# Value rows of an attention kernel made in their final order by fp32 products on 32-column strips, without a trip through DRAM

## What was changed

B is now made directly in the mixed order. Each block of 128 rows of B is four fp32 products of 32 columns (`vT` is the stationary side, `wout` with 512 columns the moving one), one for each group of 32 partitions of a PSUM bank. There are 11 blocks and 48 products in all: in one block the four groups straddle two heads and take two accumulated products each, on columns copied out beside zeros, and the last two blocks hold the remainder columns, which GpSimd picks. ACT and DVE split the blocks into `B_hi` and `B_lo` straight from PSUM. The store to `value_rows`, the loads to `B_rows` and the splits of `wout` and `vT` are gone. The values come ahead of the scores of tile 0, the first four weight chunks ahead of the scores of tile 1, the products of B between the scores of tiles 1 and 2; the chunks 4 to 7 move behind the attention of tile 0, and 8 to 11 behind that of tile 1. The orders of ACT, DVE, POOL and SP follow, and some buffers change places.

```diff
-            def values_out(heads):
-                for n in range(2 * heads[0], 2 * heads[-1] + 2):
-                    h, cols = n // 2, slice((n % 2) * HALF, (n % 2 + 1) * HALF)
-                    if n >= len(B_BANKS):
-                        te.wait_ge((staged_even, staged_odd)[n % 2], (n - len(B_BANKS)) // 2 + 1)
-                    last = three_passes(B_BANKS[n % len(B_BANKS)][0:HALF, :], (vT_hi[:, h, cols], vT_lo[:, h, cols]),
-                                        (wout_hi[:, h, :], wout_lo[:, h, :]), True, True)
-                    last.then_inc(B_done, 1)
+            def values_out(c):
+
+                bank = B_BANKS[c % len(B_BANKS)]
+                if c >= len(B_BANKS):
+                    n = c - len(B_BANKS)
+                    te.wait_ge(B_ready, n + 1)
+                for q in range(4):
+                    h = 2 * q if c < SPLIT else 2 * q + 1
+                    if c == SPLIT:
+                        cols = picked[:, q, 0, :]
+                    elif c < FULL:
+                        at = c * Q - (h % 2) * J
+                        cols = vT[:, h, at:at + Q]
+                    else:
+                        cols = picked[:, q, 2 + c - FULL, :]
+                    rows = bank[q * Q:(q + 1) * Q, :]
+                    last = te.matmul(rows, cols, wout[:, 2 * q if c == SPLIT else h, :], start=True, stop=c != SPLIT)
+                if c == SPLIT:
+                    for q in range(4):
+                        last = te.matmul(bank[q * Q:(q + 1) * Q, :], picked[:, q, 1, :], wout[:, 2 * q + 1, :],
+                                         start=False, stop=True)
+                last.then_inc(B_done, 1)
...
-            te.wait_ge(A_ready, 3 * DC)
-            scores(0)
-            turn_x(1)
-
-
             te.wait_ge(wv_loaded, 16)
             te.wait_ge(ctxT_ready, 1)
             for b, (h0, h1) in enumerate(HEAD_BANKS):
+                if b:
+                    te.wait_ge(A_ready, 3 * (DC - 1) + b)
...
-            te.wait_ge(wout_ready, 4)
+            te.wait_ge(A_ready, 3 * DC)
+            scores(0)
+            turn_x(1)
             te.wait_ge(vT_ready, 3)
-            values_out(range(0, HEADS))
-            te.wait_ge(staged_even, HEADS)
-            te.wait_ge(staged_odd, HEADS)
             turn_weights(range(0, 4))
             scores(1)
+            te.wait_ge(wout_loaded, 16)
+            te.wait_ge(picked_ready, 1)
+            te.wait_ge(W_ready, 4)
+            for c in range(BLOCKS):
+                values_out(c)
+            scores(2)
+            attend(0)
             turn_weights(range(4, 8))
-            scores(2)
-            turn_weights(range(8, 12))
-            attend(0)
             scores(3)
             attend(1)
+            turn_weights(range(8, 12))
             turns(te, step)
...
             def values_hi(c):
-                if c == 0:
-                    act_e.wait_ge(B_loaded, VALUE_LOADS)
-                    act_e.wait_ge(xn_ready, 5)
+                act_e.wait_ge(B_done, c + 1)
+                bank = B_BANKS[c % len(B_BANKS)]
                 if c < FULL:
-                    copy(B_hi[:, c, :], B_rows[:, c, :]).then_inc(B_hi_ready, 1)
-                elif c == FULL:
-                    copy(B_packed[:, 0, :], B_rows[:, FULL, :]).then_inc(packed_ready, 1)
+                    copy(B_hi[:, c, :], bank[:]).then_inc(B_hi_ready, 1)
                 else:
-                    copy(packed_high[:], B_rows[:, FULL + 1, :]).then_inc(packed_hi_ready, 1)
+                    copy(B_packed[:, 0, :], bank[:]).then_inc(packed_ready, 1)
...
             def values_lo(c):
                 dve.wait_ge(B_hi_ready, c + 1)
-                low_part(B_lo[:, c, :], B_rows[:, c, :], B_hi[:, c, :]).then_inc(B_even_ready, 1)
+                low_part(B_lo[:, c, :], B_BANKS[c % len(B_BANKS)][:], B_hi[:, c, :]).then_inc(B_ready, 1)
...
-            store_values((0, 1, 2))
-            load_bias()
+            store_x(3)
             hand_probs(0)
-            load_values(0)
-            store_values((3, 4))
-            load_values(1)
-            store_values((5, 6))
-            load_values(2)
-            store_values((7,))
-            store_x(3)
-            load_values(3)
             hand_x(3)
```

More of the change, by code:

```diff
@@ L56, in xattn_ffn @@
     HIGH_ROWS = ONE1 + 1 - (FULL + 1) * Q
-    HALF = J // 2
-    assert J == 2 * HALF and HALF <= P
+    SPLIT = J // Q
+    FIRST = J - SPLIT * Q
+    assert 0 < FIRST < Q and Q - REST < REST
     P_GROUPS = [(0, 4), (4, 8), (8, BLOCKS)]
@@ L69, in xattn_ffn @@
     x2_dram = nc.dram_tensor("x2_rows", (TILES * P, D), F32, kind="Internal").ap()
-    values_dram = nc.dram_tensor("value_rows", (HJ, D), F32, kind="Internal").ap()
     with ExitStack() as stack:
@@ L93, in xattn_ffn @@
         B_hi = sb("B_hi", [P, FULL, D], F32R)
[L94 to L97, removed]
+        B_lo = sb("B_lo", [P, FULL, D], F32R)
+        B_packed = sb("B_packed", [P, 2, D], F32R)
         at_ffn_weights = cursor[0]
@@ L164, in xattn_ffn @@
                  "r": sb("raw_wr", [P, DC, D], at=at_raw + size_of([P, DC, D])),
-                 "v": sb("raw_wv", [P, DC, D], at=at_x2)}
+                 "v": sb("raw_wv", [P, DC, D], at=at_act)}
         at = at_B
@@ L174, in xattn_ffn @@
         wk = sb("wk", [P, CC, inner], at=at)
-        x_early = sb("x_early", [P, D], at=at)
         at += size_of([P, CC, inner])
@@ L178, in xattn_ffn @@
         assert at + size_of([P, CC, inner]) <= at_ffn_weights
-        vT_hi = sb("vT_hi", [P, HEADS, J], F32R, at=at_pT)
-        vT_lo = sb("vT_lo", [P, HEADS, J], F32R, at=at_pT_rows)
-        staged = [sb(f"staged{h}", [P, 2, D], at=at_ffn_weights + h * size_of([P, 2, D])) for h in range(HEADS)]
+        vT = sb("vT", [P, HEADS, J], at=at_pT)
+        picked = sb("picked", [P, 4, 4, Q], at=at_pT_rows)
+        bias_rows = sb("bias_rows", [P, D], at=at_pT_rows + size_of([P, 4, 4, Q]))
+        x_early = sb("x_early", [P, D], at=at_x2 + 3 * size_of([P, D]))
         wout = sb("wout", [P, HEADS, D], at=at_mix)
-        wout_lo = sb("wout_lo", [P, HEADS, D], F32R, at=at_mix)
-        wout_hi = sb("wout_hi", [P, HEADS, D], F32R, at=at_mix + size_of([P, HEADS, D]))
-        assert at_mix + 2 * size_of([P, HEADS, D]) <= at_xn2T + size_of([P, DC, 2 * P + 1])
+        assert at_mix + size_of([P, HEADS, D]) <= at_act
         ctxT = sb("ctxT", [P, CC, J], at=at_probs_handed)
         ctxT_keys = sb("ctxT_keys", [P, CC, J], at=at_probs_handed + size_of([P, CC, J]))
-        packed_high = sb("packed_high", [P, D], F32R, at=at_mix)
-        packed_part = sb("packed_part", [P, D], at=at_mix + size_of([P, D]))
+        packed_high = sb("packed_high", [P, D], F32R, at=at_gate)
+        packed_part = sb("packed_part", [P, D], at=at_gate + size_of([P, D]))
+        packed_rows = sb("packed_rows", [P, D], at=at_xn2T)
         def bank(name):
@@ L222, in xattn_ffn @@
         wqT_even_ready, wqT_odd_ready = sem("wqT_even_ready"), sem("wqT_odd_ready")
-        wout_hi_ready, wout_ready = sem("wout_hi_ready"), sem("wout_ready")
         A_done, A_hi_ready, A_ready = sem("A_done"), sem("A_hi_ready"), sem("A_ready")
[L225 to L231, removed]
+        values_done, vT_ready = sem("values_done"), sem("vT_ready")
+        picked_cleared, picked_ready, bias_cleared, bias_loaded = (
+            sem("picked_cleared"), sem("picked_ready"), sem("bias_cleared"), sem("bias_loaded"))
+        B_done, B_hi_ready, B_ready = sem("B_done"), sem("B_hi_ready"), sem("B_ready")
+        packed_rows_ready, packed_hi_ready, packed_lo_ready, packed_part_ready, packed_ready = (
+            sem("packed_rows_ready"), sem("packed_hi_ready"), sem("packed_lo_ready"), sem("packed_part_ready"),
+            sem("packed_ready"))
         W_turned, W_hi_ready, W_ready = sem("W_turned"), sem("W_hi_ready"), sem("W_ready")
@@ L308, in xattn_ffn @@
         W_BANKS = [T[0], T[1], T[2], XB]
-        VALUE_LOADS = 16 * (5 * 4 + 2)
         block = stack.enter_context(nc.Block())
@@ L337, in _ @@
             load_rows(raw_w["r"], W_r, ffn_loaded["r"])
-            sp.wait_ge(keys_done, 3)
             sp.dma_start(x_early[:], xt[4 * P:5 * P, :]).then_inc(early_loaded, 16)
@@ L345, in load_bias @@
             def load_bias():
-                sp.wait_ge(B_cleared, 1)
+                sp.wait_ge(bias_cleared, 1)
                 bias = bout.rearrange("(a d) -> a d", a=1)
                 for row in (ONE1 % Q, ONE2 % Q):
[L349 to L368, removed]
+                    sp.dma_start(bias_rows[row:row + 1, :], bias).then_inc(bias_loaded, 16)
             def store_x(t):
@@ L446, in step @@
                     hand_probs(t + 2)
+            load_bias()
             store_x(2)
@@ L451, in _ @@
             store_probs(0)
-            store_values((0, 1, 2))
-            load_bias()
+            store_x(3)
             hand_probs(0)
-            load_values(0)
-            store_values((3, 4))
-            load_values(1)
-            store_values((5, 6))
```

(191 more changed lines are left out.)

## The program it belongs to

```python
def reference(x, ctx, Wq, Wk, Wv, Wout, bout, W_r, W_k, W_v, mu_r, mu_k):
    # x: 2 x 2048 x 512, ctx: 2 x 77 x 384, 8 heads of 128
    h = layernorm(x)
    q, k, v = heads(h @ Wq), heads(ctx @ Wk), heads(ctx @ Wv)   # k, v: 154 keys, of both batches
    sim = q @ k.T * 128 ** -0.5
    m = mean(sim, axis=-1)
    attn = softmax((sim - m) * 1.5 + m)
    x = x + merge(attn @ v) @ Wout + bout
    h = layernorm(x)
    prev = shifted_by_one_row(h)
    hr, hk = mu_r * h + (1 - mu_r) * prev, mu_k * h + (1 - mu_k) * prev
    return x + sigmoid(hr @ W_r.T) * (square(relu(hk @ W_k.T)) @ W_v.T)
```

## Where the time went without the edit

| what | us |
|---|---|
| median of three runs | 798.74 |
| the profiled execution, its own time | 798.89 |
| its span in the profile | 797.1 |
| TensorE (PE) busy in the span | 754.3 |
| PE busy in 0 to 20 us | 14.55 |
| PE busy in 20 to 40, 40 to 60 | 18.83, 17.30 |
| PE busy in 60 to 80, 80 to 100 | 9.47, 16.77 |
| PE busy in 100 to 120, 120 to 140 | 16.00, 13.24 |
| PE busy in 140 to 160 | 20.00 |
| PE busy in 200 to 400 (granted clock 1.00) | 200.00 |
| PE busy in 750 to 797 | 38.19 |

### Profiler output for the unedited kernel

How to read it: one execution, slowest core, us unless ns; L and a number is a source line. 1 busy time by engine, 2 the same in 40 slices (tenths; PEclk the granted TensorE clock), 3 DMA queues, 4 the chain that set the end, 5 groups by cost and what they waited for, 6 DMA issues and landing times.

```text
span 797.1 us, 13508 instructions
## 1 busy us (share of the span) xinstructions
PE 754.3 (95%) x3918; PEld 659.7 (83%) x3918; DVE 519.3 (65%) x1078; ACT 434.4 (54%) x1211; POOL 127.0 (16%) x277
## 2 busy tenths in 40 slices
PE   7984876999999999999999999999999999999977
PEld 6954765889888898989888988889898989898866
DVE  2661776676767666666777676766666677766561
ACT  2661754756656574646465664656564646555322
POOL 1100210111020212121211102021212121110211
PEclk9997798999999999999999999999999999999999
DMA  9857415444454445444443444344544444343310
GB/s 308 315 149 200 117 63 154 127 144 149 136 155 123 139 128 164 135 155 138 132 147 113 153 135 151 116 137 138 164 132 158 138 123 148 117 144 97 103 54 26
DMA packets 87584, 112.16 MB, mean 141 GB/s; under 512 B 10152, under 2 KB 61634, under 8 KB 87556
## 3 DMA queue, kind: packets, MB, share of 16 engines
q1 hardware_dynamic: 87555, 111.82, 45.2%
HBM read 61.55 MB, written 50.23 MB: 140 GB/s over the span
## 4 chain that ended last, share of the span: by engine, by line
PE 83%; DVE 6%; ACT 3%; DMA 3%; issue 2%; SPq 2%; POOL 1%; POOLq 0%; DVEq 0%; ACTq 0%
PE ffn L489 11%; PE ffn L491 11%; PE ffn L490 11%; PE scores L490 8%; PE scores L491 8%; PE attended L489 8%; PE attended L491 8%; PE attended L490 8%; PE scores L489 8%; DMA value_rows<-staged 2%; PE scores L615 1%; PE attended L527 1%; PE attended L526 1%; ACT probs L720 1%; DMA handed<-x_rows 1%
## 5 line engine op out<-in xcount | busy, mean ns | idle before, releaser
L489 PE MATMUL scores<-A_hi,xT_hi 128*128 128x462 f32 (+1 forms) x384 | 136.1, 354 | 6.3 <-DVE xT_lo L914 5.1
L490 PE MATMUL scores<-A_lo,xT_hi 128*128 128x462 f32 (+1 forms) x384 | 136.2, 355 | 0.0
L491 PE MATMUL scores<-A_hi,xT_lo 128*128 128x462 f32 (+1 forms) x384 | 135.6, 353 | 0.0
L489 PE MATMUL attended<-B_hi,pT_hi 128*128 128x512 f32 x288 | 113.4, 394 | 7.6 <-DVE pT_lo L914 7.1
L720 ACT ACTIVATE probs<-scores,neg_max 128x154 f32<-128x154 f32 x256 | 96.4, 387 | 39.4 <-DVE neg_max L969 38.8
L491 PE MATMUL attended<-B_hi,pT_lo 128*128 128x512 f32 x288 | 113.4, 394 | 0.0
L490 PE MATMUL attended<-B_lo,pT_hi 128*128 128x512 f32 x288 | 113.3, 393 | 0.0
L969 DVE TENSOR_REDUCE neg_max<-scores 128x3 f32<-128x462 f32 (+1 forms) x96 | 55.4, 583 | 81.9 <-PE scores L491 81.9
L1219 POOL TENSOR_SCALAR var<-stats 128x1 f32<-128x1 f32 x64 | 12.2, 191 | 467.6 <-DVE stats L920 466.5
L489 PEld LDWEIGHTS scores<-A_hi,xT_hi 128*128 128x128 f32 x384 | 73.5, 191 | 14.2 <-DVE xT_lo L914 6.1
L490 PEld LDWEIGHTS scores<-A_lo,xT_hi 128*128 128x128 f32 x384 | 73.4, 191 | 6.0
(11 more groups left out here) (160 smaller groups left out, 1593.7 us busy)
## 6 DMA issues: line engine op xcount, KB each, us to landing
prob_rows<-probs SPq DMA_DIRECT2D x32, 704.0 KB, 3.4
probs_handed<-prob_rows SPq DMA_DIRECT2D x128, 176.0 KB, 3.3
x_rows<-normed SPq DMA_DIRECT2D x62, 256.0 KB, 2.1
handed<-x_rows SPq DMA_DIRECT2D x248, 64.0 KB, 1.9
x_in<-in_x SPq DMA_DIRECT2D x32, 256.0 KB, 3.5
out<-x SPq DMA_DIRECT2D x32, 256.0 KB, 2.2
value_rows<-staged SPq DMA_DIRECT2D x8, 308.0 KB
B_rows<-value_rows SPq DMA_DIRECT2D x4, 576.0 KB
```

Of the source, the lines that this page charges most:

```text
L489: te.matmul(psum, left[0], right[0], start=first, stop=False)
L490: te.matmul(psum, left[0], right[1], start=False, stop=False)
L491: return te.matmul(psum, left[1], right[0], start=False, stop=last)
```

## Timing with the edit

The edit saved 3.6% of the run time.

| | us |
|---|---|
| before, median of four runs (range) | 798.2 (796.93 to 798.83) |
| after, median of four runs (range) | 769.6 (769.32 to 770.62) |
| ratio, 95% interval | 0.9644 (0.963 to 0.9659) |
| span of the profiled execution, before and after | 797.1, 768.3 |

The change takes 28.6 us off the time and 28.8 us off the span. First the page of the kernel after: busy time, and the span in 40 slices with the busy tenths of PE and its clock.

A forecast was written before the change was run, and what follows sets the result against it. PE was taken to bound the kernel from about 137 us on, with the gain in the setup before it: 26 - 3 + 9 - 8 = 24 us, giving 774 us, range 761 to 792.

The forecast's parts named there:

- The idle time: PE's waits in the setup: about 26 us of idle time can go, of which 3 us come back.
- The clock: PE in the setup, slowed after idle time: 9 us lost to lower clock, nearly all recovered.
- The products: The 48 new fp32 products of B: likeliest two strips at once, about 21 us, 8 us more than the old 12.9.
- The two bad cases: Products of B: no strips overlap, ending near 795 us; or strips one by one at half clock, 84 us, near 835 us.
- the regular loop would not move: The part from about 137 us on, bounded by PE: the change leaves it alone, so its time stays.

## Looking back

### Why the prediction was right, and where it missed

The time was put at 774 us (761 to 792), faster with a chance of 0.93; 769.6 us was measured.

**The main cause.** The old setup stored the rows of B to DRAM and loaded them back in another order, and the start of the kernel waited for it. Leaving the stores and every wait for them out of the old kernel, with its loads and all its orders kept, took the time from 798.4 to 783.1 us: 15.3 us, about half of the gain. Putting only the trip back into the new kernel took it from 769.6 to 790.4 us, 20.8 us. The two trips held up different things. In the old kernel the rows waited for their stores in memory that the weight parts take over, so ACT stood 18.6 us before it could split the first weight chunk. No run kept the trip and moved only that memory, so how much of the 15.3 us this sharing makes is open. In the new kernel the rows had to be back before the splits of B could start, and PE stood for 20.0 us. The new places of the values and of the weight chunks 4 to 11 are no part of the cause: with the old ones the new kernel took 768.2 us. The place of the products of B, behind the scores of tile 1 and not ahead of them, was not tested.

**The idle time** was read from PE's waits: 10.5 us on the low part of W_k, held up by the stores, 5.1 us on the low part of a tile's x (xT_lo) and 7.1 us on that of its probabilities (pT_lo), both put down to crowded orders of ACT and DVE, and some small ones. That is 26 us, of which 3 were let come back. PE's idle time fell from 42.8 to 22.5 us, by 20.3 against the 23 forecast. It is right that the 10.5 us are the trip: they vanish in the old kernel as soon as the trip is left out, while 6.9 us on pT_lo and 2.8 us on xT_lo stay. Not foreseen were 2.3 us on the low part of the first keys' input (xk_lo) and 1.7 us on free banks for B in the new kernel.

**The clock** was put at 9 us. The whole busy time of PE fell by 8.5 us (754.3 to 745.8), of which the products of B account for 2.0 (12.9 us before, 10.9 us now). The rest of PE's work is 3870 matmul records in both kernels, so 6.5 us come from running it at a higher clock; 1.6 us more of the kind are in the old products themselves, eight of whose passes came every 0.43 us and not 0.23. Two half-speed stretches remain in the setup, after 2.9 and 2.35 us of idle time, granted 0.51 and 0.54.

**The products** are the step that missed. An fp32 product is two passes on its strip, one group of 32 partitions of the bank. The forecast held that a strip's second pass keeps the next strip waiting, so that two run together and the 48 products take 21 us, 8 us more than the old ones. They take 10.9 us, 2.0 us less than the old ones: all four strips overlap in full, a block of four every 0.87 us. The second pass of a strip does not keep the next strip waiting. The term was mis-sized by 10 us. With the same products ordered so that neighbours share a strip, the stretch took 33.8 us in place of 12.6, and the kernel 790.8 us. Of these 21.2 us about 15.6 are the missing overlap, an estimate that takes off 2.8 us of longer waits for banks and about 2.8 us of half clock. The order in which the strips follow each other is a condition of the gain. The Trainium skill, "TensorEngine Tiling (Array Packing)", Key Properties, says that different tiles can load weights and multiply in parallel; the weight loads in fours every 0.43 us agree. In "TensorE: Matmul & The Clock Gate", Part 3, three column tiles with 512 moving columns are given with a speedup of 2.38. Here, in a steady stream, four fp32 products on four strips took 0.87 us, and so did one alone when its neighbours were on its own strip: a speedup of 4, and the measurement decides.

**The sum.** Forecast: 26 - 3 + 9 - 8 = 24 us. Measured in the spans: 20.3 us of idle time, 6.5 of clock outside the products and 2.0 of products, 28.8 us. The products came out 10 us better than forecast, the idle time 2.7 and the clock 2.5 us worse, so the errors partly cancelled, and that 769.6 us lies only 4.4 us from the forecast is in part luck. The two bad cases lay outside the stated range: 795 us if no strips overlap, and strips one by one at half clock, which the forecast put near 835 us and its own terms put near 838 (84 us in place of 12.9). The granted clock stayed at 1.00 through the products.

**That the regular loop would not move** is nearly right. The forecast left that loop alone, where PE is busy throughout. The attention of tile 2 begins 33.0 us earlier (104.07 us, 137.02 before), but the first scores after it only 29.8 us earlier (124.89, 154.73 before). The 3.1 us are given back between the two: the first keys now wait 2.35 us for xk_lo and then run at half clock. The chain that ends at this wait runs through the splits of the last weight chunks on DVE (from 104.73 us), the statistics and the exponentials of other tiles, and the work on xk. With the values and the weight chunks at their old places the wait is absent, so it goes with their new places; which of them brings it was not tested. A further 1.0 us is lost later; 0.5 us of it is a longer wait on xk_lo in the last tiles (4.7 us, 4.2 before), and the rest was not followed up.

**What stays open.** The 13.5 us between the old kernel without the trip (783.1) and the new one (769.6) were not taken apart by runs; in the spans 9.6 us of them are idle and 3.5 us busy time of PE. Its trace shows PE waiting for vT_lo (1.9 us), xT_lo (2.8), B_lo (2.0), B_packed (1.3) and pT_lo (6.9), where the new kernel waits 0.6 for xT_lo, 1.7 for B_lo, 2.9 for pT_lo and 2.3 for xk_lo. That the missing splits of `wout` and `vT` and the splits of B moved among the products account for this is argued from the waits, not shown by a run.

### What to carry to other kernels

When rows have to change partitions on their way through a setup, look first whether the product that makes them can write them to their place; with outputs of 32 partitions, four fp32 products on the four strips took the time of one here, with neighbours in the program on different strips. Price a trip through DRAM by what it keeps waiting, and not by its bytes: the work whose memory its stores still hold, and the splits that can only start once its loads have landed. And test a changed order of work apart from the change it came with: here the new places of the values and weight chunks brought nothing.

### What the runs showed of the hardware

- Four fp32 products (32 stationary, 512 moving columns) on four strips overlap completely, 0.87 us for eight records; the granted clock stayed at 1.00 through the stretch although each product fills a quarter of the columns.
- Ordered by strip over four blocks, sixteen such products took 8.9 us, ten times 0.87 us, between the 3.5 us of full overlap (4 x 0.87) and the 13.9 us of none.
- Idle stretches of 2.35 and 2.9 us were each followed by more than 3 us at a granted clock of 0.51 to 0.54, while PE had work all along. An idle stretch of 1.88 us ahead of the old products was followed by 3.5 us at 0.56 in the old kernel, and by a granted clock of 1.00 in the same kernel without the trip.
